# First attention: the small geometry statistics on VectorE spread one or two per sub-step over twelve sub-steps, and the copies of a column dropped

**Trace summary.** One profiled execution on the slowest core, in us unless ns is written; L12 is line 12 of the kernel. 1 busy time (PEld: TensorE's weight loads), 2 busy tenths in 40 slices (PEclk: granted clock), 3 DMA queues, 4 the chain that ended last, 5 costly groups with the idle time before them and its releaser, 6 DMA issues. The chain is left out here.

```text
span 2333.9 us, 39104 instructions
## 1 busy us (share of the span) xinstructions
PE 1862.6 (80%) x12343; PEld 1141.0 (49%) x12344; DVE 1612.0 (69%) x3496; ACT 1477.7 (63%) x2762; POOL 595.6 (26%) x638
## 2 busy tenths in 40 slices
PE   3578787878787877776998988898874699999990
PEld 1345454545454544442333333333233588888880
DVE  3488898888888888865766666766725455555556
ACT  1398989989898989962466676666661233333333
POOL 4331314150504141014102211211111233333320
PEclk9789999989998989987899999989985799999995
DMA  1211212121212121102111133443335411111116
GB/s 41 73 58 43 68 40 67 40 67 43 62 46 59 48 62 40 42 10 82 29 33 56 42 92 123 146 132 123 121 120 232 177 48 49 45 45 45 45 41 220
DMA packets 143652, 172.38 MB, mean 74 GB/s; under 512 B 27457, under 2 KB 123922, under 8 KB 141458
## 3 DMA queue, kind: packets, MB, share of 16 engines
q1 hardware_dynamic: 135010, 149.59, 20.7%
q0 software_dynamic: 7488, 20.46, 2.9%
q10 hardware_dynamic: 1008, 0.54, 0.1%
HBM read 105.47 MB, written 65.01 MB: 73 GB/s over the span
## 5 line engine op out<-in xcount | busy, mean ns | idle before, releaser
L1256 DVE TENSOR_REDUCE NM<-sP 128x1 f32<-128x512 f32 x512 | 332.5, 684 | 183.4 <-PE sP L1134 180.4
L1066 ACT ACTIVATE PT<-tP 128x512 f32<-128x512 f32 x512 | 286.1, 604 | 215.3 <-PE tP L1145 214.4
L478 ACT ACTIVATE YZ<-YZ,gsc 128x512 f32<-128x512 f32 (+3 forms) x512 | 341.5, 705 | 65.1 <-DVE YZ L665 65.1
L1502 ACT ACTIVATE H<-hP,B1T 128x256 f32<-128x256 f32 x312 | 130.8, 470 | 264.7 <-PE hP L1581 264.2
L676 DVE CUSTOM_DVE_ANT_0 YZ<-SeP,YZ 128x512 f32<-128x512 f32 (+3 forms) x512 | 238.9, 485 | 63.6 <-PE SeP L543 60.0
L542 PE MATMUL SeP<-SMV,SST 128*128 128x512 f16 (+3 forms) x512 | 164.0, 326 | 115.2 <-DVE mn L676 113.5
L456 ACT ACTIVATE XL<-mP 128x512 f32<-128x512 f32 (+1 forms) x384 | 219.2, 572 | 15.7 <-PE mP L553 15.5
L665 DVE SCALAR_TENSOR_TENSOR YZ<-YZ,XL 128x1280 f32<-128x1280 f32 x128 | 197.4, 1542 | 45.3 <-ACT YZ L470 44.9
L1134 PE MATMUL sP<-STK,STQ 112*128 112x512 f16 x512 | 206.0, 404 | 28.2 <-DVE NM L1256 19.7
L464 ACT ACTIVATE PTa<-tPa 128x512 f32<-128x512 f32 (+1 forms) x384 | 222.6, 580 | 7.0 <-PE tPa L574 6.2
L568 PE MATMUL tPa<-ident,YZ 128*128 128x128 f32 x1280 | 221.1, 291 | 1.6 <-ACT PTa L464 1.2
(11 more groups left out here) (306 smaller groups left out, 4025.0 us busy)
## 6 DMA issues: line engine op xcount, KB each, us to landing
X<-in_L_ffn_W SPq DMA_DIRECT2D x32, 512.0 KB, 4.1
weight_planes<-X SPq DMA_DIRECT2D x64, 256.0 KB, 2.4
SST<-planes_a_scratch SPq DMA_DIRECT2D x384, 32.0 KB, 1.8
SMV<-planes_a_scratch SPq DMA_DIRECT2D x384, 32.0 KB, 1.8
planes_a_scratch<-HI SPq DMA_DIRECT2D x64, 128.0 KB, 1.7
planes_a_scratch<-LO SPq DMA_DIRECT2D x64, 128.0 KB, 1.8
Y<-results_scratch SPq DMA_DIRECT2D x16, 512.0 KB, 8.5
STQ<-planes_scratch SPq DMA_DIRECT2D x96, 64.0 KB, 2.6
```

The source lines that it names most:

```text
L478: act.activation(w, w, ACT.Square, bias=gsc[:, b % 2, 1, i, hh:hh + 1], scale=gsc[:, b % 2, 0, i, hh:hh + 1]).then_inc(hyp_ready, 1)
L1066: act.activation(PT[:, p % 4, par, kt, :], tP[x % 3][:, :], ACT.Exp).then_inc(exp_done, 1)
L1256: dve.tensor_reduce(NM[:, g % 2, col:col + 1], sP[n % 2][:, :], AX.X, ALU.max, negate=True).then_inc(max_done, 1)
```

**Timings so far.**

| what | value |
|---|---|
| median of 3 runs | 2342.22 us (2337.88 to 2342.59) |
| the profiled execution, its own time | 2335.69 us |
| its span in the trace | 2333.9 us |
| busy in the span: PE, PEld | 1862.6 us (80%), 1141.0 us (49%) |
| busy in the span: DVE, ACT, POOL | 1612.0 us (69%), 1477.7 us (63%), 595.6 us (26%) |
| mean granted TensorE clock | 0.905 |
| busy from 485 to 607 us (122 us): DVE, ACT, PE, POOL | 105.38, 108.73, 98.43, 37.14 us |

**Computes.**

```python
def _expmap0(u):
    u0, us = u[..., :1], u[..., 1:]
    mink = -u0 * u0 + jnp.sum(us * us, axis=-1, keepdims=True)
    nomin = jnp.sqrt(jnp.maximum(mink, 1e-08))
    r = jnp.sinh(nomin) * u / nomin
    space = r[..., 1:]
    time = jnp.sqrt(1.0 + jnp.sum(space * space, axis=-1, keepdims=True))
    return jnp.concatenate([time, space], axis=-1)
...
scores_euclid = jnp.einsum('bhtd,bhsd->bhts', q, k) / math.sqrt(D)
qn = q / jnp.maximum(jnp.linalg.norm(q, axis=-1, keepdims=True), 1e-12) * safe_scale
kn = k / jnp.maximum(jnp.linalg.norm(k, axis=-1, keepdims=True), 1e-12) * safe_scale
q_hyp, k_hyp = _expmap0(qn), _expmap0(kn)
inner = -jnp.einsum('bhti,bhsi->bhts', q_hyp[..., :1], k_hyp[..., :1]) \
        + jnp.einsum('bhtd,bhsd->bhts', q_hyp[..., 1:], k_hyp[..., 1:])
mdot = jnp.maximum(-inner, 1.0 + 1e-06)
scores_hyper = -(jnp.arccosh(mdot) ** 2) / curv_k
scores = (1.0 - alpha) * scores_euclid + alpha * scores_hyper      # alpha: per token and head
attn = jax.nn.softmax(jnp.where(causal, scores, -inf), axis=-1) * spike_mask
```

**Patch.** Between them, twelve sub-steps (-52 to -41) now hold what five held, one to three operations each. The column 0 of the squares, which four copies per batch put into a buffer of its own (SQ0), is read where it lies, with a stride of 16 elements; the product F2 is written to its place in `stat` directly, so its copy goes too. The roots on ScalarE, the scaling on GpSimd, the norm's statistics and the column writes into HY move by one sub-step; the two writes of `gsc` move by two, and the reduction of the squares comes one sub-step later.

```diff
-                            b = at_batch(n, -39 + 2 * half)          # POOL: HY
+                            b = at_batch(n, -38 + 2 * half)
...
-                        b = at_batch(n, -41)                         # ACT: root
+                        b = at_batch(n, -40)
...
-                        b = at_norm(n, 121, 151)                     # ACT: sd
+                        b = at_norm(n, 121, 152)
...
                                 ins.then_inc(pb_out, 1)
-                                dve.wait_ge(pb_out, nth[kind, i, b] + 1)
-                                ...  # bn_stats, bn_aggr of the two row tiles, here
-                        for kind, i, b in pieces(n, 4, "q"):
+                        for kind, i, b in pieces(n, 3, "w"):
+                            dve.wait_ge(pb_out, nth[kind, i, b] + 1)
+                            ...  # bn_stats, bn_aggr of the two row tiles, here
+                        for kind, i, b in pieces(n, 5, "q"):
                             dve.wait_ge(sq_ready, NT * b + i + 1)
                             chain(dve.tensor_reduce(SS[:, 2 * H * i:2 * H * (i + 1)], SQ[:, i, :, :], AX.X, ALU.add))
-                            chain(dve.tensor_copy(SQ0[:, 2 * H * i:2 * H * (i + 1)], SQ[:, i, :, 0]))
-                        b = at_batch(n, -51)
+                        b = at_batch(n, -52)
                         if b is not None:
                             dve.wait_ge(ea_ready, b + 1)
                             chain(dve.tensor_scalar(AI[:, 0, :, :], AI[:, 1, :, :], 1.0, None, ALU.add))
                             chain(dve.reciprocal(al, AI[:, 0, :, :]))
+                        b = at_batch(n, -51)
+                        if b is not None:
+                            chain(dve.tensor_scalar(A, SS, 1e-24, None, ALU.max))
+                            chain(dve.reciprocal(G1, A))
+                        b = at_batch(n, -50)
+                        if b is not None:
                             if b >= 1:
                                 dve.wait_ge(qe_ready, NT * b)
                             dve.tensor_scalar(st[:, 9, 0:NT * H]..., al[:, :, 0:H], 0.25, -0.25, ALU.mult, ALU.add).then_inc(qs_ready, 1)
                             chain(dve.tensor_scalar(spk[:, b % 3, :], al[:, :, H], thr[:, 0:1], None, ALU.is_gt))
-                        b = at_batch(n, -50)
-                        if b is not None:
-                            chain(dve.tensor_scalar(A, SS, 1e-24, None, ALU.max))
-                            chain(dve.reciprocal(G1, A))
                             chain(dve.tensor_scalar(R2, G1, s2[:, 0:1], None, ALU.mult))
-                            chain(dve.scalar_tensor_tensor(A, SQ0, -2.0, SS, ALU.mult, ALU.add))
+                        b = at_batch(n, -49)
+                        if b is not None:
+                            chain(dve.scalar_tensor_tensor(by_tile(A), SQ[:, :, :, 0], -2.0, by_tile(SS), ALU.mult, ALU.add))
                             chain(dve.tensor_tensor(G1, A, R2, ALU.mult))
+                        b = at_batch(n, -48)
+                        if b is not None:
                             chain(dve.tensor_scalar(MK, G1, 1e-8, None, ALU.max))
-                        b = at_batch(n, -48)
-                        if b is not None:
                             chain(dve.tensor_scalar(Q, MK, SINH[7], None, ALU.mult))
-                            for k in range(6, 0, -1):
-                                chain(dve.scalar_tensor_tensor(Q, Q, SINH[k], MK, ALU.add, ALU.mult))
-                        b = at_batch(n, -46)
+                        for m in range(3):
+                            b = at_batch(n, -47 + m)
+                            if b is not None:
+                                chain(dve.scalar_tensor_tensor(Q, Q, SINH[6 - 2 * m], MK, ALU.add, ALU.mult))
+                                chain(dve.scalar_tensor_tensor(Q, Q, SINH[5 - 2 * m], MK, ALU.add, ALU.mult))
+                        b = at_batch(n, -44)
                         if b is not None:
                             chain(dve.tensor_scalar(G1, Q, 1.0, None, ALU.add))
                             chain(dve.tensor_tensor(A, G1, G1, ALU.mult))
-                            chain(dve.tensor_tensor(F2, A, R2, ALU.mult))
-                            chain(dve.tensor_tensor(Q, SS, SQ0, ALU.subtract))
-                            chain(dve.tensor_tensor(A, Q, F2, ALU.mult))
-                        b = at_batch(n, -44)
+                        b = at_batch(n, -43)
                         if b is not None:
                             if b >= 1:
                                 dve.wait_ge(root_ready, b)
-                            chain(dve.tensor_copy(stat[:, :, 0:2 * H], by_tile(F2)))
+                                dve.wait_ge(space_ready, NT * b)
+                                dve.wait_ge(hy_ready, b)
+                            chain(dve.tensor_tensor(stat[:, :, 0:2 * H], by_tile(A), by_tile(R2), ALU.mult))
+                            chain(dve.tensor_tensor(by_tile(Q), by_tile(SS), SQ[:, :, :, 0], ALU.subtract))
+                        b = at_batch(n, -42)
+                        if b is not None:
+                            chain(dve.tensor_tensor(by_tile(A), by_tile(Q), stat[:, :, 0:2 * H], ALU.mult))
                             chain(dve.tensor_scalar(stat[:, :, 2 * H:4 * H], by_tile(A), 1.0, None, ALU.add))
+                        b = at_batch(n, -41)
+                        if b is not None:
                             dve.tensor_tensor(stat[:, :, 4 * H:5 * H], al[:, :, 0:H],
                                               rcurv[...], ALU.mult).then_inc(stat_ready, 1)
-                        b = at_batch(n, -35)
+                        b = at_batch(n, -34)
                         ...  # HY columns, hy_ready
+                        b = at_batch(n, -33)
+                        if b is not None:
                             ...  # gsc, two operations
```

More of the change, by code:

```diff
@@ L435, in _ @@
                                 pool.tensor_tensor(XR[:, i, :], XR[:, i, :], bout[:, :], ALU.add).then_inc(xr_ready, 1)
-                        b = at_norm(n, 124, 153)
+                        b = at_norm(n, 124, 154)
                         if b is not None:
@@ L652, in chain @@
                         dve.wait_ge(dve_a, step[0])
-                    SS, SQ0, A, MK, G1, R2, Q, F2 = (st[:, k, :] for k in (0, 1, 2, 3, 4, 5, 6, 7))
+                    SS, A, MK, G1, R2, Q = (st[:, k, :] for k in (0, 2, 3, 4, 5, 6))
                     al = st[:, 8, 0:NT * (H + 1)].rearrange("p (i h) -> p i h", i=NT)
@@ L726, in _ @@
                                 ins.then_inc(pb_out, 1)
-                                dve.wait_ge(pb_out, nth[kind, i, b] + 1)
[L728 to L734, removed]
-                        for kind, i, b in pieces(n, 4, "q"):
+                        for kind, i, b in pieces(n, 3, "w"):
+                            dve.wait_ge(pb_out, nth[kind, i, b] + 1)
+                            if i == 0 and b >= 1:
+                                dve.wait_ge(rn_ready, b)
+                            for r in range(2 * i, 2 * i + 2):
+                                chain(dve.bn_stats(bst[:, r, :], Y[:, b % 2, r, :]))
+                                ins = dve.bn_aggr(mv[:, r, :], bst[:, r, :])
+                            if i == 1:
+                                ins.then_inc(var_ready, 1)
+                        for kind, i, b in pieces(n, 5, "q"):
                             dve.wait_ge(sq_ready, NT * b + i + 1)
                             chain(dve.tensor_reduce(SS[:, 2 * H * i:2 * H * (i + 1)], SQ[:, i, :, :], AX.X, ALU.add))
-                            chain(dve.tensor_copy(SQ0[:, 2 * H * i:2 * H * (i + 1)], SQ[:, i, :, 0]))
-                        b = at_batch(n, -51)
+                        b = at_batch(n, -52)
                         if b is not None:
@@ L748, in _ @@
                             chain(dve.tensor_scalar(spk[:, b % 3, :], al[:, :, H], thr[:, 0:1], None, ALU.is_gt))
-                        b = at_batch(n, -50)
+                            chain(dve.tensor_scalar(R2, G1, s2[:, 0:1], None, ALU.mult))
+                        b = at_batch(n, -49)
                         if b is not None:
-                            chain(dve.tensor_scalar(A, SS, 1e-24, None, ALU.max))
-                            chain(dve.reciprocal(G1, A))
-                            chain(dve.tensor_scalar(R2, G1, s2[:, 0:1], None, ALU.mult))
-                            chain(dve.scalar_tensor_tensor(A, SQ0, -2.0, SS, ALU.mult, ALU.add))
+                            chain(dve.scalar_tensor_tensor(by_tile(A), SQ[:, :, :, 0], -2.0, by_tile(SS), ALU.mult, ALU.add))
                             chain(dve.tensor_tensor(G1, A, R2, ALU.mult))
-                            chain(dve.tensor_scalar(MK, G1, 1e-8, None, ALU.max))
                         b = at_batch(n, -48)
                         if b is not None:
```

(8 more changed lines are left out.)

**Forecast.** VectorE was taken to bound the statistics stretches, ScalarE the rest. Copies (2.35 us) plus a third head (roughly 1 us) gave about 3.4 us per batch, times seven 24 us: 2318 us, range 2298 to 2337 us.

**Effect.** The edit hardly moved the run time (-0.44%).

| | before | after |
|---|---|---|
| median of 6 runs each, us | 2340.05 (2333.28 to 2343.93) | 2331.22 (2322.46 to 2335.74) |
| ratio after to before | | 0.9956, 95% interval 0.9936 to 0.9976 |
| profiled execution: own time, span, us | 2335.69, 2333.9 | 2335.74, 2333.9 |
| DVE, ACT, POOL busy in it, us | 1612.0, 1477.7, 595.6 | 1617.1, 1476.8, 613.7 |
| spacing of the batches, us | 118.01 | 116.97 |

The account below looks back on a forecast made before the run.

Parts of the forecast that it names:

- VectorE sets the pace where the statistics run, ScalarE elsewhere, where nothing is lost again: First attention: VectorE limits 20 us of statistics per batch, costing ScalarE about 6.7 us; time regained there isn't lost later.
- Each batch sheds 2.35 us of VectorE work, the removed copies: Statistics on VectorE: dropping four column copies and one product copy saves 2.35 us per batch.
- the sum: VectorE time of the removed copies per batch: 4 x 0.53 + 0.22 = 2.35 us.
- The strided reads are nearly free: Statistics on VectorE: the strided reads that replace the column copies cost nothing or nearly nothing.
- The other operations stay at about 8 us: The remaining statistics operations on VectorE still take about 8 us per batch, over three heads instead of two.
- A third head takes up more, so each stall becomes short: Statistics over three heads: the third head's idle VectorE time takes up roughly 1 us more, and each stall becomes short.
- The strongest way to the other side: Late operations delay the cubic and meet GpSimd's work: 1.5 us lost per batch, about 2353 us; slower by over 0.2%: 0.08.
- the place at the end of a head: Operations in the last two sub-steps of every head delay the cubic directly, so all three heads stall.
- GpSimd's work beside it: More late statistics operations meet GpSimd's work, which may stretch one of them from 0.52 to 1.14 us.
- the likeliest case: Whole kernel: about 3.4 us less per batch, 2318 us; chance 0.81 for faster by over 0.2%.

**Why the prediction was wrong.**

The main cause of the measured outcome: spreading the statistics shortened ScalarE's stalls, but the new places put them, and the cubic behind them, beside more GpSimd instructions that hold VectorE up, and this took back more than half of the gain. The change made the batches closer by 1.04 us. With GpSimd's instructions beside the statistics cut short in both orders, the old and the spread one (which leaves part of the computation out), the same change made them closer by 2.75 us (115.58 to 112.83 us) and the kernel faster by 22.4 us (2319.62 to 2297.23 us). Besides the column copies, 28 statistics operations of the seven batches started inside a GpSimd instruction before the change and 48 after; GpSimd's full work cost VectorE 4.6 us of busy time per batch in the new order and 3.4 us in the old. So the old order suffered from it as well: the short GpSimd instructions alone brought its batches 2.43 us closer (118.01 to 115.58 us), more than the change did. The difference of 1.2 us of busy time is most, not all, of the 1.71 us by which the gap of the orders grew; the rest is not assigned.

The forecast of 3.4 us per batch and 24 us in all comes near the size of the change without these collisions, but that is in part luck, as its largest term, the copies, gave nothing at the old places.

- **VectorE sets the pace where the statistics run, ScalarE elsewhere, where nothing is lost again.** Right in the main. The first five heads of a batch took all of the gain (45.13 to 44.09 us), the other eleven none (72.88 us both times). But not every operation in VectorE's full stretch is on the path, as the copies show.
- **Each batch sheds 2.35 us of VectorE work, the removed copies.** This step failed, twice. VectorE's busy time did not fall at all, it rose by 1.44 us per batch: the operation that now reads with a stride rose from 0.29 to 1.25 us, the product that is now written to its place from 0.29 to 1.25 us. And the column copies were not on the path: dropped alone, at the old places, they took 1.33 us per batch off VectorE's busy time and left the kernel's time where it was (ratio 1.0000, interval 0.9984 to 1.0016). Two of the four fell where ScalarE was busy 9.53 of 10 us; behind the third VectorE waited 0.95 us for TensorE anyway, and 1.67 us once the copy was gone; and the fourth was short (0.18 us, where the sum had 0.53 us for each). The forecast took the price of an operation from its row and did not look at what its neighbours waited for.
- **The strided reads are nearly free.** Right: 0.375 against 0.293 us in the old place. In the new place a contiguous operand takes 1.24 us as well.
- **The other operations stay at about 8 us.** This failed too, and it is what made up for the dropped copies: their durations belong to their places. Added up over the seven batches, they took 8.9 us per batch before and 11.3 us after, and with GpSimd's instructions short 7.3 us in the old order and 7.5 us in the new. The clamp among the statistics, for example, takes 0.61 us in the new order, and 0.22 us there when GpSimd's instructions are short.
- **A third head takes up more, so each stall becomes short.** The direction holds: the longest wait of ScalarE for the cubic fell from 3.5 to 2.4 us. Their sum in some four batches hardly did, 37.2 to 33.8 us. With GpSimd's instructions short, it fell to 18.5 us, the longest to 1.0 us.
- **The strongest way to the other side** named both candidates, the place at the end of a head and GpSimd's work beside it. The second was shown to take 1.71 us per batch of the change's gain, and it was priced at nothing in the likeliest case, though the profile before had the sign: operations of one kind and size whose maximum was twice their median, and a copy of 32 columns that took 185 ns at the least and 533 ns in the median.

The Trainium skill, page "SBUF — State Buffer", section "Who interferes with whom", states that a VectorE instruction with two SBUF inputs contends with a GpSimd instruction that reads SBUF, that the shared port pair is an exclusive lock, and that issue order decides who blocks. The trace agrees for the two long operations, the strided one and the product: they started at 465.34 and 480.05 us inside GpSimd instructions that ended at 466.43 and 481.14 us, and ended 0.16 us later.

How the 1.04 us divides is told by one trace each, in the first five heads of a batch: 45.13 us before, 44.55 us with the spread alone and the copies put back, 44.09 us with the whole change, and 45.25 us with the copies dropped alone. So the spread gave about 0.6 us, and dropping the copies 0.46 us, in the new order only. The times are too coarse to confirm these shares: the spread with the copies put back measured 0.9992 of the time before (0.9976 to 1.0009), the whole change 0.9956 (0.9936 to 0.9976). What stays open is how much the place at the end of a head costs by itself: with short GpSimd instructions the new order still has 3.7 us of ScalarE idle time per batch in these heads. In the runs with short GpSimd work the copies were not tried apart either.

**What to carry to other kernels.**

In this kernel the duration of a VectorE operation was a property of its place as much as of its size (0.29 and 1.25 us for one operation of 128x128): before moving operations between steps, lay GpSimd's timeline beside VectorE's, and look at the min and max of a row, not only at its median. Removing work from a full engine pays only where no other engine sets the pace, and only for instances behind which it does not stand idle anyway. When a cost is suspected to come from a neighbour, shorten the neighbour in both the old and the new order: the gap of the two tells how much of the change's gain the neighbour took.

**What the runs showed of the hardware.**

- The statistics operations on VectorE that started during a GpSimd instruction, the reductions aside, ended 0.04 to 0.16 us after that instruction, all 47 before and all 48 after: 0.14 to 0.16 us for the operations of 128x128 with two tensor inputs in SBUF, 0.08 us for scalings, clamps and a product of 128x64, 0.04 us for the column copies. In the kernel before one of them was the clamp L756, 1.14 us from 466.80 us, during GpSimd's difference from 466.70 to 467.85 us.
- It depends on the operands. In the trace after, within one GpSimd instruction:

```profile
472.69 1.16 POOL L430 TENSOR_TENSOR LO<-QFa,HI 128x512 f16<-128x512 f32 x1
```

```profile
472.79 0.42 DVE L676 CUSTOM_DVE_ANT_0 YZ<-SeP,YZ 128x256 f32<-128x256 f32 x1
...
473.14 0.85 DVE L767 SCALAR_TENSOR_TENSOR st<-st 128x128 f32<-128x128 f32 x1
```

  L676, which reads one input from PSUM, takes 0.42 us, as its other instances of this size do around it (0.41 to 0.42 us), while L767, with both inputs in SBUF, ends at 473.99 us, 0.14 us after GpSimd's 473.85 us. The reduction over one SBUF input took 672 to 678 ns in all its 32 instances before, 24 of which ran beside a GpSimd square. The same section of the Trainium skill's page "SBUF — State Buffer" says that `tensor_reduce` never contends on this chip; these rows agree.
- GpSimd waits in the same way for the VectorE operation that runs when it starts. Its difference takes 1.16 us at 472.69 us, although L767 waits beside it. It is recorded with 1.48 us where the diagonal L683 (464.45 to 465.42 us) was running at its start and with 1.62 us where the clamp L689 (479.03 to 480.12 us) was, and both times it ended 1.01 to 1.02 us after that operation. The two long operations, which started later, did not lengthen it.
- TensorE's granted clock is low where the stalls are: 0.59 and 0.55 in the two 10 us stretches of the statistics before, 0.66 and 0.66 after, and 1.00, its level of 2.4 GHz, in the stretches where ScalarE is busy for 9.9 of 10 us or more. The values between are means over stretches that hold this level and that of 1.2 GHz. In the statistics stretches TensorE was busy 6.05 and 7.42 of 10 us before, 5.60 and 7.31 after. Which of the two, stall or clock, brings about the other, no run here separates.
